# Row chunks of an adjacency matrix streamed in pairs, one transfer for two, and a parted last row

### What is the reference?

```python
# x: 8192x128, A = adj: 8192x8192, all fp32
xw    = x @ weight
scale = sum(d_list * filt * d_list, axis=0)
x1    = layernorm(x + A @ (scale[:, None] * (A @ xw)) + bias)
deg   = A.sum(axis=0)
out   = layernorm(x1 + (A.T @ x1) / deg[:, None])
```

### What does the change do?

The list of blocks becomes a list of units. A group may hold two neighbouring rows, whose units alternate: rows 0 and 1 of phase 1 (chunks 1 to 7), rows 0/1, 2/3, 4/5, 6/7 of phase 2 save for the blocks on the diagonal and one lone block, and rows 0/1, 2/3, 4/5 of phase 3; rows 6 and 7 of phase 3 stay single. For a pair of units one transfer brings 2048 columns into two neighbouring slots, issued once both slots are free; only the first two units are loaded singly. Work begins with chunk 1 of x, and the blocks of rows 1 and 2 of phase 1 are reordered, with other accumulators for row 2. Pieces of x and y that two neighbouring groups use are split once. The follow-up of the second row of a pair is placed 4 units later than the distances say. The sum of scale moves from ahead of VectorE's first unit to unit 16. In the last row, the last four units are multiplied for columns 0 to 511 first and then for 512 to 1023; the follow-up of each half is a chain of its own, x1 is summed ahead of it, VectorE normalises the last two tiles, and each half is stored by itself.

```diff
+Unit = namedtuple("Unit", "group phase row chunk u dual wide")
+
...
 def schedule(NC):
 
-    blocks = [(1, 0, J, False) for J in range(NC)]
-    for I in range(1, NC - 1):
+
+    groups = [(1, (0, 1), J, False) for J in range(1, NC)] + [(1, (0,), 0, False)]
+    groups += [(1, (2,), 2, False), (1, (2,), 3, False), (1, (1,), 0, True)]
+    for I in range(2, NC - 1):
         singles, duals = list(range(I, NC)), list(range(I))
-        lead = 3 if I == 1 else 1
-        blocks += [(1, I, J, False) for J in singles[:lead]]
-        singles = singles[lead:]
+        if I == 2:
+            groups.append((1, (2,), 4, False))
+            singles = singles[3:]
+        else:
+            groups.append((1, (I,), I, False))
+            singles = singles[1:]
         while singles or duals:
-            blocks += [(1, I, J, True) for J in duals[:1]] + [(1, I, J, False) for J in singles[:1]]
+            groups += [(1, (I,), J, True) for J in duals[:1]] + [(1, (I,), J, False) for J in singles[:1]]
             singles, duals = singles[1:], duals[1:]
     I = NC - 1
-    blocks.append((1, I, I, False))
+    groups.append((1, (I,), I, False))
     for k in range(NC - 3):
-        blocks += [(1, I, k, True), (2, 0, k, False)] + [(2, 1, k, False)] * (k > 0)
-    blocks += [(1, I, NC - 3, True), (1, I, NC - 2, True)]
-    for k in range(NC - 3, NC):
-        blocks += [(2, 0, k, False), (2, 1, k, False)]
+        groups += [(1, (I,), k, True), (2, (0, 1) if k else (0,), k, False)]
+    groups += [(1, (I,), NC - 3, True), (1, (I,), NC - 2, True)]
+    groups += [(2, (0, 1), k, False) for k in range(NC - 3, NC)]
     for I in range(2, NC, 2):
-        for J in range(I, NC):
-            blocks += [(2, I, J, False)] + [(2, I + 1, J, False)] * (J > I)
-    return blocks + [(3, c, J, False) for c in range(NC) for J in range(NC)]
+        groups += [(2, (I, I + 1) if J > I else (I,), J, False) for J in range(I, NC)]
+    for c in range(0, NC - 2, 2):
+        groups += [(3, (c, c + 1), J, False) for J in range(NC)]
+    return groups + [(3, (c,), J, False) for c in (NC - 2, NC - 1) for J in range(NC)]
+
+
+def units_of(groups):
+
+
+    units = []
+    for g, (phase, rows, J, dual) in enumerate(groups):
+        for u in range(UNITS):
+            for k, I in enumerate(rows):
+                wide = len(rows) == 2 and (g, u) != (0, 0)
+                units.append(Unit(g, phase, I, J, u, dual, k + 1 if wide else 0))
+    return units
...
-    for b, (phase, I, J, dual) in enumerate(blocks):
...
+    for n, unit in enumerate(units):
+        begins.setdefault((unit.phase, unit.row), n)
+        ends[unit.phase, unit.row] = n + 1
+        if unit.dual:
+            first_dual.setdefault(unit.row, n)
+
+    LAG = 4
+    ended = {(phase, end + (LAG if (phase, I - 1) in ends and ends[phase, I - 1] == end - 1 else 0)): I
+             for (phase, I), end in ends.items()}
...
-        if phase == 3:
+    splits, retire, split_of, splits_before, latest = [], [], {}, {}, {}
+    for n, unit in enumerate(units):
+        if unit.phase == 3:
...
+        half = unit.u // HALF
+        for op in ((0, 1) if unit.dual else (0,) if unit.phase == 1 else (1,)):
+            mine = (op, unit.chunk, half)
+            at, group = latest.get(mine, (0, -2))
+            if group < unit.group - 1:
+                at = len(splits)
+                splits_before.setdefault(max(0, n - W_AHEAD), []).append(at)
+                splits.append(mine)
+                retire.append(0)
+            latest[mine] = at, unit.group
+            split_of[n, op] = at
+            retire[at] = n + 1
+
+
+    loads_of, loads = [], [0] * RAW_RING
+    for n, unit in enumerate(units):
+        if unit.wide == 2:
+            loads_of.append(loads_of[-1])
+        else:
+            loads[n % RAW_RING] += 16
+            loads_of.append((n % RAW_RING, loads[n % RAW_RING]))
...
-        stats = sb("stats", [P, UNITS, 6])
+        stats = sb("stats", [P, 2, UNITS, 6])
...
         def main_of(phase, I):
-            return 2 * (I % 2) if phase == 1 else I % 4
+            if phase == 1:
+                return 1 if I == 2 else 2 * (I % 2)
+            return I % 4
...
+        LAST = NC - 1
+        SUM_X1 = TOTAL - UNITS
+        PARTS = (range(HALF), range(HALF, UNITS))
+
+        BY_DVE = 2
...
-            load_x(0, 0)
-            for b, (phase, I, J, dual) in enumerate(blocks):
-                units = A_units if phase == 3 else AT_units
-                for u in range(UNITS):
-                    n = UNITS * b + u
-                    if n >= RAW_RING:
-                        sp.wait_ge(unit_done, n - RAW_RING + 1)
-                    sp.dma_start(slot(raw, n, RAW_RING),
-                                 units[J, u, :, I * CHUNK:(I + 1) * CHUNK]).then_inc(raw_loaded[n % RAW_RING], 16)
-                    if n == 1:
-                        load_x(0, 1)
-                    if phase == 1 and I == 0 and u in (3, 5) and J + 1 < NC:
-                        load_x(J + 1, u // 5)
...
-            sp.wait_ge(normed, 2 * NC)
-            sp.dma_start(out_chunks[NC - 1], rows_of(NC - 1)).then_inc(stored, 16)
-            sp.wait_ge(stored, 16 * NC)
+            load_x(1, 0)
+            for n, unit in enumerate(units):
+                if unit.wide < 2:
+                    matrix = A_units if unit.phase == 3 else AT_units
+                    slots = 2 if unit.wide else 1
+                    at, cols = (n % RAW_RING) * CHUNK, unit.row * CHUNK
+                    if n + slots > RAW_RING:
+                        sp.wait_ge(unit_done, n + slots - RAW_RING)
+                    sp.dma_start(raw[:, at:at + slots * CHUNK],
+                                 matrix[unit.chunk, unit.u, :, cols:cols + slots * CHUNK]
+                                 ).then_inc(raw_loaded[n % RAW_RING], 16)
+                if n == 1:
+                    load_x(1, 1)
+                if unit.phase == 1 and unit.row == 0 and unit.u in (3, 5) and unit.chunk:
+                    load_x((unit.chunk + 1) % NC, unit.u // 5)
+                c = due(3, n, STORE)
+                if c is not None:
+                    sp.wait_ge(normed, norm_no(3, c) + 1)
+                    sp.dma_start(out_chunks[c], rows_of(c)).then_inc(stored, 16)
+            for k, tiles in enumerate(PARTS):
+                sp.wait_ge(part_normed, k + 1)
+                if k == len(PARTS) - 1:
+                    sp.wait_ge(rest_normed, 1)
+                at = slice(tiles[0], tiles[-1] + 1)
+                sp.dma_start(out_chunks[LAST][:, at, :], last_rows[:, at, :]).then_inc(stored, 16)
+            sp.wait_ge(stored, 16 * (LAST + len(PARTS)))
...
-            for e in range(2 * NC):
+            for e in range(2 * NC - 1):
                 pool.wait_ge(var_ready, e + 1)
                 if e >= 2:
                     pool.wait_ge(normed, e - 1)
                 pool.tensor_tensor(rstd[:, e % 2, :], var[:, e % 2, :], minus_half[:, :], ALU.pow).then_inc(rstd_ready, 1)
+            pool.wait_ge(normed, 2 * NC - 2)
+            for k in range(len(PARTS)):
+                pool.wait_ge(part_var, k + 1)
+                pool.tensor_tensor(last_few(rstd, k), last_few(var, k), few(minus_half, k),
+                                   ALU.pow).then_inc(part_rstd, 1)
...
-            copy_out(3, NC - 1)
-            norm_rows(2 * NC - 1, range(UNITS)).then_inc(normed, 1)
+            for n, unit in enumerate(units):
+                for m in splits_before.get(n, ()):
...
+                first_slot, count = loads_of[n]
+                act.wait_ge(raw_loaded[first_slot], count)
+                if n >= HI_RING:
+                    act.wait_ge(unit_done, n - HI_RING + 1)
...
+            act.wait_ge(turned, turn_no(3, LAST))
+            for k in range(len(PARTS)):
+                act.wait_ge(part_done, k + 1)
+                act.activation(columns(turn, k), columns(flat(main_of(3, LAST)), k), ACT.Copy).then_inc(part_copied, 1)
+            for k, tiles in enumerate(PARTS):
+                act.wait_ge(part_shift, k + 1)
+                for t in tiles if k < len(PARTS) - 1 else tiles[:-BY_DVE]:
+                    done = act.activation(last_rows[:, t, :], last_rows[:, t, :], ACT.Identity,
+                                          bias=shift[:, (2 * NC - 1) % 2, t:t + 1],
+                                          scale=rstd[:, (2 * NC - 1) % 2, t:t + 1])
+                done.then_inc(part_normed, 1)
...
+            def sum_scale():
+                dve.wait_ge(small_loaded, 48)
+                dve.tensor_tensor(filt_sb, d_sb, filt_sb, ALU.mult).then_inc(scale_step, 1)
...
+                dve.wait_ge(scale_step, NR + 1)
+
...
+            def sum_x1():
+                dve.tensor_tensor(last_rows, by_row(x1_hi, LAST).bitcast(F32),
+                                  by_row(x1_lo, LAST).bitcast(F32), ALU.add).then_inc(x1_summed, 1)
+
+            def sum_part(k):
+                dve.wait_ge(part_turned, k + 1)
```

(255 more changed lines are left out.)

125 lines of the change are left out of this document (20 added, 105 removed).

### Where does the old version spend its time?

The page is one execution under the profiler, slowest core; times in us unless marked ns, Lnnn a source line. Parts: engine busy times, 40 slices in busy tenths (PEclk is TensorE's granted clock), DMA queues, the critical chain, the costliest instruction groups (busy, mean ns, idle before and its releaser), DMA issues.

```text
span 2156.6 us, 26149 instructions
## 1 busy us (share of the span) xinstructions
PE 2126.6 (99%) x9472; PEld 1756.3 (81%) x9472; DVE 1761.3 (82%) x1833; ACT 1571.1 (73%) x2199; POOL 85.0 (4%) x23
## 2 busy tenths in 40 slices
PE   7999999999999999999999999999999999999996
PEld 6788888888888888888888888887888888888885
DVE  7989696876675755676769999999989989899895
ACT  7878595766564644665558897988788788887875
POOL 0000000000000000000000101020101020010020
PEclk9999999999999999999999999999999999999998
DMA  9999797887877776788879999999999999999995
GB/s 370 397 351 369 245 356 258 269 295 244 265 249 218 233 225 193 257 279 269 301 243 362 375 384 373 388 358 370 380 395 383 389 389 386 396 378 392 389 385 195
DMA packets 206401, 698.27 MB, mean 324 GB/s; under 512 B 21568, under 2 KB 38336, under 8 KB 206272
## 3 DMA queue, kind: packets, MB, share of 16 engines
q1 hardware_dynamic: 205696, 696.34, 89.7%
q10 hardware_dynamic: 576, 0.26, 0.0%
HBM read 692.32 MB, written 4.19 MB: 323 GB/s over the span
## 4 chain that ended last, share of the span: by engine, by line
PE 61%; issue 30%; DMA 3%; DVE 3%; POOL 2%; ACT 0%; SPq 0%; POOLq 0%; ACTq 0%; DVEq 0%
PE acc L558 60%; DMA raw<-AT 3%; POOL rstd L273 2%; DVE raw_r L466 2%; PE acc L528 1%; DVE stats L396 0%; ACT below L312 0%; DMA bias_sb<-bias 0%; DVE below L375 0%; PE acc L537 0%; DVE turn L371 0%; SPq L247 0%; DVE y_r L424 0%; DVE w_lo L359 0%; POOLq L106 0%
## 5 line engine op out<-in xcount | busy, mean ns | idle before, releaser
L466 DVE TENSOR_TENSOR raw_r<-raw,hi 128x1024 fp32r<-128x1024 f32 x1312 | 1541.8, 1219 | 119.6 <-ACT hi L333 70.6
L333 ACT ACTIVATE hi<-raw 128x1024 fp32r<-128x1024 f32 x800 | 834.4, 1058 | 212.7 <-DMA raw<-A 119.8
L558 PE MATMUL acc<-hi,w_hi 128*128 128x512 f32 x2048 | 597.2, 391 | 11.6 <-DVE w_lo L359 10.1
L558 PE MATMUL acc<-raw_r,w_hi 128*128 128x512 f32 x2048 | 596.1, 390 | 0.3
L558 PE MATMUL acc<-hi,w_lo 128*128 128x512 f32 x2048 | 594.9, 389 | 0.0
L330 ACT ACTIVATE hi<-raw 128x1024 fp32r<-128x1024 f32 x512 | 535.5, 1049 | 25.2 <-DMA raw<-AT 19.7
L558 PEld LDWEIGHTS acc<-hi,w_hi 128*128 128x128 f32 x2048 | 383.1, 188 | 92.8 <-issue 11.9
L558 PEld LDWEIGHTS acc<-raw_r,w_hi 128*128 128x128 f32 x2048 | 383.5, 188 | 84.7 <-DVE raw_r L466 5.5
L558 PEld LDWEIGHTS acc<-hi,w_lo 128*128 128x128 f32 x2048 | 384.8, 188 | 80.5
L558 PE MATMUL acc<-raw_r,feats_r 128*128 128x512 f32 x1024 | 315.8, 390 | 1.4 <-DVE raw_r L466 1.4
L558 PE MATMUL acc<-hi,feats_r 128*128 128x512 f32 x1024 | 316.1, 390 | 0.0
(11 more groups left out here) (43 smaller groups left out, 214.5 us busy)
## 6 DMA issues: line engine op xcount, KB each, us to landing
raw<-AT SPq DMA_DIRECT2D x800, 512.0 KB, 5.0
raw<-A SPq DMA_DIRECT2D x512, 512.0 KB, 5.4
feats<-x SPq DMA_DIRECT2D x16, 256.0 KB, 11.9
out<-below SPq DMA_DIRECT2D x8, 512.0 KB, 6.5
below<-d ACTq DMA_DIRECT2D x1, 96.0 KB, 4.1
below<-filt ACTq DMA_DIRECT2D x1, 96.0 KB, 4.8
w_sb<-weight ACTq DMA_DIRECT2D x1, 64.0 KB, 2.8
bias_sb<-bias ACTq DMA_DIRECT2D x1, 0.5 KB, 5.6
```

Of the source, the lines that this page charges most:

```text
L333: act.activation(slot(hi, n, HI_RING), slot(raw, n, RAW_RING), ACT.Copy).then_inc(hi_ready, 1)
L466: dve.tensor_tensor(slot(lo, n, RAW_RING), slot(raw, n, RAW_RING), slot(hi, n, HI_RING).bitcast(F32), ALU.subtract).then_inc(lo_ready, 1)
L558: done = pe.matmul(acc[into][:, h, :], w, tile[:, h * BANK:(h + 1) * BANK], start=start, stop=False, skip_group_check=True)
```

### How long did it take before?

| what | value |
|---|---|
| time, median of 3 (lowest to highest) | 2158.19 us (2157.98 to 2158.54) |
| profiled execution: time, span | 2158.43 us, 2156.6 us |
| TensorE busy, matmul instructions | 2126.6 us (99%), 9472 |
| VectorE / ScalarE / GpSimd busy | 1761.3 / 1571.1 / 85.0 us |
| mean granted TensorE clock | 0.997 of full speed |
| DMA | 698.27 MB, mean 324 GB/s, nearly all in packets of 2 to 8 KB |
| transfers of raw from AT / from A | 800 / 512, 512 KB each, 5.0 / 5.4 us from issue to landing |
| TensorE's longest wait for another engine | 10.1 us, for VectorE's w_lo, at the start |
| power on GpSimd (rstd), phase 3 rows | 3.69 to 11.64 us each; the last row's 1.64 us |

### What did the forecast say?

TensorE was taken to bound nearly the whole span, with its matmuls unchanged and time to gain only at start and end. 2158.2 - 9 (start) - 6.5 (end) + 3 (paired follow-ups) = 2145.7, taken as 2145 us, range 2135 to 2154.

### Faster or slower?

New time over old: 0.9956, so close to no change.

The changed kernel takes 2148.95 us (median of 6, 2147.37 to 2150.49) against 2158.39 us before (2157.98 to 2158.68): a ratio of 0.9956, 95% interval 0.9943 to 0.9969, so 9.4 us faster, inside the forecast range and 4 us above the forecast. The profiled execution's span is 2147.6 us (2156.6 before).

The account below looks back on a forecast made before the run.

Parts of the forecast that it names:

- The start: Stretches within the first 100 us: about 18 us lost, DMA the limit; earlier w_lo and spread x save 9 us.
- The earlier first matmul: Kernel start: w_lo goes ahead of scale's sum, but DMA stays near its limit longer, so this is partly waited away.
- The end: After the last matmul: 17.4 us exposed; halves shorten the follow-up, the first running under the second's matmuls; 6.5 us saved.
- Two rows' follow-ups at once: Paired rows: about 12 us of VectorE work in 17 units sparing 2 us; half a us each, 3 us lost.
- the shorter lead of a paired transfer: Paired units: a transfer waiting for two slots shortens VectorE's lead over TensorE, which must cover 10 us.
- The strongest way to the other side: Lead too short: seven pairs cost 3 us each, start gains nothing, only the end's 6.5 us stand; 2173 us; slower 0.08.

### Why was the prediction right, and where its sizes were off?

The kernel became 9.4 us faster (2158.39 to 2148.95 us) because two stretches in which TensorE did not run at its pace became shorter, by 6.9 us at the start and 7.8 us at the end; paired rows of phase 2 took back about 4 of them. The prediction named all three terms, with 9, 6.5 and 3 us, and 2145 us. That the sum came within 4 us is in part luck: the end gave 1.3 us more than forecast, and 2.9 us of the start came from a term that the forecast did not have.

**The start: right cause, 9 us forecast, 6.9 measured.** It said that x, read inside the first 64 units, keeps the DMA at its limit and TensorE below its pace, and that spreading x over 120 units gives it back. With the new order but every unit in a transfer of its own, phase 1 (taken to its last product with the weight) ended at 1135.5 us instead of 1139.5; with paired transfers too, at 1132.6. So the order and the earlier w_lo gave 4.0 us, less than half of the 9. With w_lo late again but all else as changed phase 1 ended 1.4 us later, which leaves some 2.6 us for the order; no kernel had the order alone. The larger transfers, for which the prediction had no term, gave 2.9: in the limited stretch from 40 to 100 us the DMA moved 409 to 413 GB/s instead of 398 to 402, and the first 200 us held 819 unit matmuls instead of 806. In the whole time they do not stand out: with single transfers the kernel took 2149.95 us, 1.0 us more, within the spread of the changed kernel (2147.37 to 2150.49). The Trainium skill's page "DMA: Bandwidth & Descriptors" (section "Why small descriptors are slow (HBM only)") puts a fixed cost on each packet; the traces agree in direction, with 152414 packets in the whole kernel instead of 206417 and 2.7% more GB/s in that stretch. By the traces' packet records between 40 and 100 us a packet of 8192 bytes took 317.6 ns on average and one of 4096 bytes 165.0, so that a large one saves 12.4 ns on the two that it replaces (3.8%): the packets' cost is enough for the 2.7%.

**The earlier first matmul: right that it is partly waited away again.** With the sum of scale ahead of VectorE's first unit, as before the change, the first matmul began at 12.2 us instead of 6.8, and the kernel took 2148.84 us against 2148.95. TensorE had 7 matmuls less by 40 us, 1.6 us of the 5.4, and phase 1 ended 1.4 us later, which the time no longer shows.

**The end: right cause, 6.5 us forecast, 7.8 measured.** The prediction took all 17.4 us behind the last matmul as exposed. With the last row alone put back as it was the kernel took 2156.41 us, 7.5 us more. After the change the first half's chain begins under the second's matmuls, each half has one sum of 1.12 us instead of three of 1.22 us for all, and 9.5 us instead of 17.4 pass behind the last matmul. GpSimd's power took 1.01 us for each half at this place.

**Two rows' follow-ups at once: the cost is there, in another place and size.** The prediction said that a pair's two follow-ups keep VectorE from TensorE's units, and gave every pair half a microsecond, 3 us together, phase 3's pairs among them. Measured: phase 3's pairs cost nothing that shows (2149.09 us with all rows of phase 3 single). What cost was phase 2: with its rows 2 to 7 taken singly, and everything else as changed, the kernel took 2144.76 us, 4.2 us less. From the end of phase 1 to phase 3's first matmuls with lo went from 297.0 back to 294.4 us (294.3 before the change) and phase 3 from 708.1 to 706.4 us (705.1 before, to which the four transposes ahead of the parted row's last matmuls add 0.6). The step that failed was to price each pair alone. In phase 3 128 units lie between the ends of two pairs, and from 1500 us on the profile shows no wait of TensorE for VectorE; in phase 2 rows 4 and 5 end 24 units ahead of rows 6 and 7, the follow-ups of all four meet at the start of phase 3, and the pairing lets the first row of each pair end 7 units later as well. Four stretches around phase 3's start after the change (busy us of TensorE, weight loads, VectorE, ScalarE, GpSimd):

```profile
1400.00:1420.00 20.00, 20.00 (x98) 16.75 (x97) 20.00 (x30) 14.12 (x15) 0.00 (x0) 1.00 0.99 360
1420.00:1440.00 20.00, 19.17 (x87) 14.87 (x86) 20.00 (x34) 13.31 (x14) 10.86 (x2) 1.00 0.98 363
1440.00:1460.00 20.00, 19.14 (x87) 15.15 (x85) 20.00 (x34) 20.00 (x31) 2.52 (x1) 1.00 0.93 346
1460.00:1480.00 20.00, 18.62 (x80) 14.61 (x79) 18.47 (x28) 13.86 (x18) 11.75 (x2) 1.00 0.90 327
```

VectorE (third) has no pause for 60 us, and in the fourth stretch a short one; TensorE loses 3.1 us there, all of it in waits for VectorE's lo, 1.4 before the change. A full VectorE is not new: between 1400 and 1500 us it was busy for 100.0 us before and for 97.6 after. So it is not VectorE's load that grew, but TensorE's waits for it. Unit matmuls between 1400 and 1500 us fell from 420 to 403, some 2.8 us apart from the transposes of one more row, and were 415 with phase 2's rows 2 to 7 single. Putting the second row's follow-up 4 units later still (8 instead of 4) gave 2146.24 us: it cured the stretch ahead of phase 3 (293.7 us) but not phase 3 (708.3 us). The prediction's other reason, the shorter lead of a paired transfer, does not account for phase 3: with single transfers phase 3 kept its loss (707.6 us). That the meeting of the follow-ups on VectorE is what TensorE waits for is read from these rows; VectorE's load was not changed by itself.

**The strongest way to the other side** (2173 us, each of seven pairs 3 us and no gain at the start) did not come: the three pairs of phase 2's rows 2 to 7 cost 4.2 us together, and phase 3's nothing that shows.

**Open:** whether the paired transfers add to the loss ahead of phase 3. With single transfers the stretch from phase 1's end to phase 3 took 295.0 us, but four traces with the changed code there took 295.3 to 298.0. By themselves they need not: with paired transfers and the follow-ups 8 units apart it took 293.7 us.

### What carries over to other kernels?

A stretch that runs at the DMA's limit is gained by moving loads out of it and by larger packets (2.9 us here at the end of phase 1); of a start 5.4 us earlier only 1.4 were left there. Parting the last row's follow-up, which has nothing behind it, into two chains gave 7.5 us. Work that each row leaves behind for a nearly full engine must be laid against the distance to the next rows' work: bursts 128 units apart cost nothing that shows, those of phase 2's rows 2 to 7, 56 and 24 units apart, 4.2 us together. Price a follow-up by what else the engine has in the same stretch, not by the pair.

### What did the runs show of the hardware?

GpSimd's power of 128x8 numbers, a task of 1.64 us at the idle end of the kernel before, took up to 11.72 us while VectorE ran its two-input subtractions, and VectorE itself then waited for it (timeline of the changed kernel, GpSimd and then VectorE):

```profile
1457.48 2.55 POOL L347 TENSOR_TENSOR rstd<-var,minus_half 128x8 f32<-128x8 f32 x1 [21.10 <-DVE var L514]
1466.31 11.72 POOL L347 TENSOR_TENSOR rstd<-var,minus_half 128x8 f32<-128x8 f32 x1 [6.28 <-DVE var L514]
```

```profile
1478.06 0.17 DVE L518 SCALAR_TENSOR_TENSOR shift<-mean,rstd 128x8 f32<-128x8 f32 x1 [1.53 <-POOL rstd L347]
```

The Trainium skill's page "GPSIMD Engine Reference" (section "Key points") says that GpSimd shares its SBUF interfaces with VectorE and contends with its instructions of two SBUF inputs; by that rule, the trace agrees: the power took 2.49 to 11.72 us between VectorE's subtractions and 1.01 us (for 128x4) where VectorE had nothing like them to do. No run took VectorE's work away alone.

At an equal DMA share (1.02 to 1.04), the rate was 394 GB/s with x and single transfers before, 398 to 402 with x spread, and 409 to 413 with 1024 KB transfers: the share alone does not tell how much a limited stretch could still give. The packet records between 40 and 100 us tell more: one of x's packets of 512 bytes took 28 ns on average, one of raw's 4096 bytes 165 ns and one of 8192 bytes 318 ns, which is 18, 25 and 26 bytes per ns on one DMA engine. x's small packets thus lower what a full DMA moves; with x read, from 100 to 140 us, the kernel before moved 409 GB/s with single transfers:

```profile
100.00:140.00 40.00, 39.55 (x183) 32.76 (x182) 39.54 (x39) 36.15 (x68) 0.00 (x0) 1.00 1.03 409
```
